# A graph network in two layers on one Trainium2 core: row factors spread by DMA in place of TensorE, and another order of work where one graph's stage ends

## The edit

- U is no longer split: TensorE turns the fp32 U into four rows of PSUM, ScalarE copies them into four partitions of SBUF (the first rows of `nT`), and four transfers on ScalarE's DMA queue, of 512 KB of writes each, repeat one such row over the 128 partitions of `ub`. `pick`, `split_u`, the eight products per graph and ScalarE's four copies per graph are gone.
- The first weighting of each head waits for its own transfer, and the copy of the first head's numerator waits for all four, since `nT` is written over.
- Weighting 31 of a pass stands ahead of `head(g - 1, 2)` on VectorE.
- h1 is turned into `e_ps[1]` instead of `om_ps`, once VectorE has read turned h there; the fourth head is turned back into `om_ps` instead of `e_ps[1]`.

```diff
@@ -603,11 +596,10 @@
...
         V, U = sb("V", [P, R, H]), sb("U", [P, R, H])

-        rest, hdif = argu, argb[:].rearrange("p r h -> p (r h)")
-        parts = sb("parts", [P, R, 3, H], BF16)
-        uT = sb("uT", [3 * H, N], BF16)
+        hdif = argb[:].rearrange("p r h -> p (r h)")
         qs = [sb(f"qs{i}", [P, N]) for i in range(Q_RING)]
         nT = sb("nT", [E + 1, N])
+        uT = nT[0:H, :]
         nsum, ninv = sb("nsum", [P, R]), sb("ninv", [P, R])
...
@@ -626,24 +618,23 @@
...
         flat = lambda a: a.rearrange("p a n -> p (a n)")
         o_ps = (om_ps[:, 0, :], om_ps[:, 1, :])
-        u_turned = om_ps[0:3 * H, 1, :].bitcast(BF16)
-        spread_in = (n_ps, om_ps, om_ps, om_ps)
-        h1T_in = om_ps
+        u_turned = om_ps[0:H, :, :]
+        h1T_in = e_ps[1]
         ends_turned, tops_all = n_ps[0:2 * H, 0, 0:P], n_ps[:, 1, 0:2 * H]
         low_turned, low_all = e_ps[0][0:1, 0, 0:P], e_ps[0][:, 1, 0:1]
-        head_in = (e_ps[1], e_ps[0], om_ps, e_ps[1])
+        head_in = (e_ps[1], e_ps[0], om_ps, om_ps)
         num = lambda h: head_in[h][:, :, 0:4 * (E + 1)].rearrange("p a (r e) -> p a r e", r=4)
...
         S = {n: ctx.enter_context(nc.semaphore("f_" + n)) for n in (
...
@@ -704,14 +695,14 @@
...
                 last.then_inc(S["hT_psum"], 1)

-            def scores(g, r, do2):
+            def scores(g, r, do1):
                 n = g * R + r
...
                     need(pe, S["hT_ready"], (g + 1) * 2 * C)
                     need(pe, S["ahT_ready"], (g + 1) * 2 * C)
-                if r == 1 and do2:
-                    need(pe, S["head_done"], (g - 1) * H)
+                if r == 1 and do1:
+                    need(pe, S["h1T_ready"], g * C)
                 if r >= 2:
...
@@ -742,7 +733,7 @@
...
                     need(pe, S["h_hi_ready"], g + 1)
                     if do1:
-                        need(pe, S["ub_ready"], g * H)
+                        need(pe, S["ut_ready"], g)
                 need(pe, S["pT_ready"], m + 1)
...
@@ -756,10 +747,10 @@
...
                 last.then_inc(S["o_ready"], 1)

-            def turn_h1(g, c):
+            def turn_h1(g, c, turned=0):
                 if c == 0:
                     need(pe, S["h1_ready"], g + 1)
-                    need(pe, S["head_done"], (g - 1) * H + 3)
+                    need(pe, S["ahT_ready"], turned * 2 * C)
                 else:
...
@@ -786,27 +777,17 @@
...

             def turn_u(g):
-                need(pe, S["parts_ready"], g + 1)
-                for r in range(R):
-                    last = pe.transpose(u_turned[:, r * P:(r + 1) * P], parts[:, r, :, :].rearrange("p k h -> p (k h)"), identb[:])
+                need(pe, S["ex_ready"], g * 3 + 1)
+                for r in range(R):
+                    last = pe.transpose(u_turned[:, r // 4, (r % 4) * P:(r % 4 + 1) * P], U[:, r, :], ident[:])
                 last.then_inc(S["ut_psum"], 1)
-
-            def spread_u(g, h):
-                if h == 0:
-                    need(pe, S["ut_ready"], g + 1)
-                if h >= 2:
-                    need(pe, S["ub_ready"], g * H + h)
-                for half_ in range(2):
-                    last = pe.matmul(spread_in[h][:, half_, :], pick[:, h, :], uT[:, half_ * 512:(half_ + 1) * 512],
-                                     start=True, stop=True)
-                last.then_inc(S["ub_psum"], 1)

...
                 if u == 0:
                     need(pe, S["hb_ready"], g + 1)
-                    need(pe, S["ub_ready"], g * H + 1)
+                    need(pe, S["arg_ready"], g + 1)
                 if j == 0:
...
@@ -823,6 +804,8 @@
...
                 if h == 2:
                     need(pe, S["x1_ready"], tiles)
+                if h == 3:
+                    need(pe, S["head_done"], g * H + 3)
                 for i in range(R):
...
@@ -837,7 +820,7 @@
...
                 for r in range(R):
                     if do0:
-                        scores(g, r, do2)
+                        scores(g, r, do1)
                     if do2 and r == 0:
...
@@ -849,14 +832,9 @@
...
                         if r == 3:
                             turn_u(g - 1)
-                        if r == 4:
-                            spread_u(g - 1, 0)
-                            spread_u(g - 1, 1)
                         if r == 5:
-                            spread_u(g - 1, 2)
                             units(0, 2)
                         if r == 6:
-                            spread_u(g - 1, 3)
                             units(2, EARLY)
...
@@ -871,7 +849,7 @@
...
                         turn_h(g + 1, 1)
                     if do0 and u == TURN1_AT:
-                        turn_h1(g, 0)
+                        turn_h1(g, 0, g + 2 if more else 0)
                     if do1:
...
@@ -958,15 +936,19 @@
...
             def copy_uT(g):
                 need(act, S["ut_psum"], g + 1)
-                act.activation(uT[:], u_turned, ACT.Copy).then_inc(S["ut_ready"], 1)
-
-            def copy_u(g, h):
-                need(act, S["ub_psum"], g * H + h + 1)
-                act.activation(ub[h], flat(spread_in[h][:]), ACT.Copy).then_inc(S["ub_ready"], 1)
+                act.activation(uT, flat(u_turned), ACT.Copy).then_inc(S["ut_ready"], 1)
+
+            def spread_u(g, h):
+
+                need(act, S["ut_ready"], g + 1)
+                act.dma_start(ub[h], uT[h:h + 1, :].unsqueeze(1).broadcast_to([1, P, N])).then_inc(S[f"ub{h}_in"], 16)

...
                 need(act, S["unit_done"], g * UNITS + (h + 1) * R)
                 need(act, S["head_psum"], g * H + h)
+                if h == 0:
+                    for k_ in range(H):
+                        need(act, S[f"ub{k_}_in"], (g + 1) * 16)
                 act.activation(nT[:], flat(n_ps[0:E + 1]), ACT.Copy).then_inc(S["nT_ready"], 1)
...
@@ -984,11 +966,8 @@
...
                         if r == 3:
                             copy_uT(g - 1)
-                        if r == 4:
-                            copy_u(g - 1, 0)
-                            copy_u(g - 1, 1)
-                        if r in (5, 6):
-                            copy_u(g - 1, r - 3)
+                            for h in range(H):
+                                spread_u(g - 1, h)
                     if do0 and 0 < r < R - 1:
...
@@ -1121,7 +1100,7 @@
...
                 dve.tensor_tensor(argb[:], d, highest_d, ALU.subtract)
                 dve.tensor_tensor(argu[:], hw[:, :, D:D + H], highest_d, ALU.add).then_inc(S["arg_step"], 1)
-                need(dve, S["arg_step"], g * 5 + 1)
+                need(dve, S["arg_step"], g + 1)
                 dve.tensor_scalar(argb[:], argb[:], -CAP, None, ALU.max)
...
@@ -1130,23 +1109,10 @@
...
                                          ALU.mult, ALU.max).then_inc(S["good_step"], 1)

-            def split_u(g):
-
-                need(dve, S["ex_ready"], g * 3 + 3)
-                dve.tensor_copy(parts[:, :, 0, :], U[:]).then_inc(S["arg_step"], 1)
-                need(dve, S["arg_step"], g * 5 + 2)
-                dve.tensor_tensor(rest[:], U[:], parts[:, :, 0, :], ALU.subtract).then_inc(S["arg_step"], 1)
-                need(dve, S["arg_step"], g * 5 + 3)
-                dve.tensor_copy(parts[:, :, 1, :], rest[:]).then_inc(S["arg_step"], 1)
-                need(dve, S["arg_step"], g * 5 + 4)
-                dve.tensor_tensor(rest[:], rest[:], parts[:, :, 1, :], ALU.subtract).then_inc(S["arg_step"], 1)
-                need(dve, S["arg_step"], g * 5 + 5)
-                dve.tensor_copy(parts[:, :, 2, :], rest[:]).then_inc(S["parts_ready"], 1)
-
             def weigh(g, p, u):
                 h, j = u // R, u % R
                 if j == 0:
-                    need(dve, S["ub_ready"], g * H + h + 1)
+                    need(dve, S[f"ub{h}_in"], (g + 1) * 16)
                 if u == 0:
...
@@ -1247,8 +1213,6 @@
...
                 if do0:
                     leaky(g, 2)
-                if do1:
-                    split_u(g - 1)
                 if do0:
...
@@ -1317,10 +1281,9 @@
...
                 if more:
                     scale_hT(g + 1, 1, 1)
-                units(30, 31)
+                units(30, 32)
                 if do1:
                     head(g - 1, 2)
-                units(31, 32)
             stats_of_x(0, 0)
             shifted(0, mv0, rstd0, shift0, S["rstd0_ready"], S["sh0_ready"])
             for c in range(C):

```

More of the change, by code:

```diff
@@ L84, in constants @@
         "ones8": sb("ones8", [2 * H, P], F32),
-        "pick": sb("pick", [3 * H, H, P], BF16),
         "wf": sb("wf", [P, C, WF], F32),
     }
-    identb, one, half, ones8, pick, wf = (k[n] for n in ("identb", "one", "half", "ones8", "pick", "wf"))
+    identb, one, half, ones8, wf = (k[n] for n in ("identb", "one", "half", "ones8", "wf"))
     ident, aT, wa, bgb, eps = (k[n] for n in ("ident", "aT", "wa", "bgb", "eps"))
@@ L136, in _ @@
             pool.memset(ones8[:], 1.0).then_inc(filled, 1)
```

(24 more changed lines are left out.)

## What the kernel has to compute

```python
h = relu(layernorm(x))
x = x + L0(h, adj)                        # layer 0: softmax over edges of leaky(h a . h), times h
h = relu(layernorm(x))
h1 = einsum('bnd,hde->bhne', h, W)        # layer 1: 4 heads of 64
weight = mask * (e_src[:, :, :, None] + e_dst[:, :, None, :])
weight = where(adj == 0, NEG, leaky_relu(weight, 0.01))
attention = softmax(weight, axis=-1)
dst = einsum('bhij,bhje->bhie', attention, h1) + bias
out = relu(dst) + h1                      # then a layer norm per head
x = x + out
```

## Baseline

| | before |
|---|---|
| median of three runs | 2143.51 us (2143.34 to 2146.43) |
| profiled execution, its own time | 2140.86 us |
| its span | 2138.9 us |
| TensorE (PE) busy | 1992.8 us, 93% |
| VectorE (DVE) busy | 1757.4 us, 82% |
| ScalarE (ACT) busy | 989.6 us, 46% |
| GpSimd (POOL) busy | 392.0 us, 18% |
| DMA, mean over the span | 48 GB/s |
| chain that ended last | DVE 50%, PE 27%, issue 14% |

### Its profile

How to read it: one execution, slowest core, us unless ns; L and a number is a source line. 1 busy time by engine, 2 the same in 40 slices (tenths; PEclk the granted TensorE clock), 3 DMA queues, 4 the chain that set the end, 5 groups by cost and what they waited for, 6 DMA issues and landing times.

```text
span 2138.9 us, 27609 instructions
## 1 busy us (share of the span) xinstructions
PE 1992.8 (93%) x9613; PEld 1198.7 (56%) x9613; DVE 1757.4 (82%) x3346; ACT 989.6 (46%) x1265; POOL 392.0 (18%) x290
## 2 busy tenths in 40 slices
PE   4889999999999999999999999999999999999984
PEld 3765555665556556555565555566555555655521
DVE  2558889797988979798897978979798897979785
ACT  1654454544545445454545445454454544545310
POOL 2111202222021221202222120222201122120101
PEclk9999999999999999999999999999999999999987
DMA  4211112021111202121030211202111120200000
GB/s 113 71 48 50 30 58 62 21 89 31 60 40 40 79 21 79 30 69 42 20 99 21 69 31 50 69 20 89 31 60 40 38 81 21 79 10 21 1 20 20
DMA packets 168788, 102.89 MB, mean 48 GB/s; under 512 B 4799, under 2 KB 168642, under 8 KB 168642
## 3 DMA queue, kind: packets, MB, share of 16 engines
q1 hardware_dynamic: 168576, 100.94, 15.5%
q10 hardware_dynamic: 66, 0.01, 0.0%
HBM read 84.17 MB, written 16.78 MB: 47 GB/s over the span
## 4 chain that ended last, share of the span: by engine, by line
DVE 50%; PE 27%; issue 14%; ACT 2%; DMA 2%; POOL 2%; DVEq 1%; SPq 0%; POOLq 0%; ACTq 0%
DVE f_qs L1153 22%; PE f_e_ps L721 11%; PE f_n_ps L813 7%; PE f_n_ps L776 4%; DVE f_ahT_pT_lo L1090 3%; DVE f_xs L1097 2%; DVE f_ahT_pT_hi L1090 2%; DVE f_hst L1173 2%; DMA f_adj<-in_adj 2%; DVE f_y L1170 2%; DVE f_y L1166 2%; DVE f_stats L1050 2%; PE f_e_ps L727 2%; DVE f_hT_hs_lo L1058 2%; DVE f_ahT_pT_lo L1059 1%
## 5 line engine op out<-in xcount | busy, mean ns | idle before, releaser
L813 PE MATMUL f_n_ps<-f_qs,f_hb 128*65 128x512 f32 x2048 | 933.0, 596 | 30.2 <-DVE f_qs L1153 25.2
L1153 DVE SCALAR_TENSOR_TENSOR f_qs<-f_ub,f_V,f_mT 128x1024 f32<-128x1024 f32 x512 | 669.6, 1324 | 9.7 <-PE f_n_ps L813 7.5
L813 PEld LDWEIGHTS f_n_ps<-f_qs,f_hb 128*65 128x65 f32 x2048 | 267.0, 138 | 499.3 <-issue 433.0
L919 ACT ACTIVATE f_T<-f_e_ps 128x1024 f32<-128x1024 f32 x128 | 131.0, 1024 | 280.0 <-PE f_e_ps L727 280.0
L1065 DVE CUSTOM_DVE_ANT_0 f_T<-f_e_ps,f_T 128x1024 f32<-128x1024 f32 x128 | 156.2, 1221 | 113.6 <-issue 61.8
L721 PE MATMUL f_e_ps<-f_hT_hs_hi,f_ahT_pT_hi 128*128 128x512 f32 x512 | 236.3, 462 | 5.0 <-DVE f_ahT_pT_lo L1059 5.0
L1355 POOL TENSOR_TENSOR f_hrstd<-f_hvar,half 128x32 f32<-128x32 f32 x16 | 118.4, 7402 | 467.1 <-DVE f_hvar L1188 467.1
L721 PE MATMUL f_e_ps<-f_hT_hs_lo,f_ahT_pT_hi 128*128 128x512 f32 x512 | 201.8, 394 | 0.0
L721 PE MATMUL f_e_ps<-f_hT_hs_hi,f_ahT_pT_lo 128*128 128x512 f32 x512 | 201.6, 394 | 0.0
L1364 POOL TENSOR_SCALAR f_off<-f_adj 128x1024 bf16<-128x1024 uint32 x120 | 151.5, 1263 | 191.5 <-DMA f_adj<-in_adj 155.3
L1351 POOL TENSOR_TENSOR f_idle_p<-one 128x1 f32<-128x1 f32 x96 | 41.3, 430 | 780.7 <-DMA f_adj<-in_adj 780.7
(11 more groups left out here) (142 smaller groups left out, 2632.1 us busy)
## 6 DMA issues: line engine op xcount, KB each, us to landing
f_adj<-in_adj SPq DMA_DIRECT2D x120, 512.0 KB, 3.8
f_xs<-in_x SPq DMA_DIRECT2D x16, 1024.0 KB, 5.7
out<-f_y SPq DMA_DIRECT2D x16, 1024.0 KB, 4.5
f_qs<-in_adj SPq DMA_DIRECT2D x8, 512.0 KB, 6.1
wa<-in_L_gnn_W SPq DMA_DIRECT2D x4, 64.0 KB, 2.2
aT<-in_L_gnn_a SPq DMA_DIRECT2D x4, 1.0 KB, 2.2
attn_rows<-in_L_gnn_a_src ACTq DMA_DIRECT2D x1, 5.0 KB
attn_rows<-in_L_gnn_a_dst ACTq DMA_DIRECT2D x1, 5.0 KB
```

What stands on the lines that cost most here:

```text
L813: last = pe.matmul(n_ps[0:E + 1, half_, :], hb[:, j, h, :], qs[u % Q_RING][:, half_ * 512:(half_ + 1) * 512], start=(j == 0), stop=(j == R ...
L919: act.activation(T[:, r, :], flat(e_ps[r % 2][:]), ACT.Relu, scale=4.0).then_inc(S["pos_ready"], 1)
L1153: dve.scalar_tensor_tensor(qs[u % Q_RING][:], ub[h], V[:, j, h:h + 1], mT[p][:, j, :], ALU.max, ALU.mult)\
```

## On the chip

Slower: a run takes 36.0% more time than it did.

| | before | after |
|---|---|---|
| median of four runs | 2144.97 us (2143.34 to 2148.89) | 2916.34 us (2914.91 to 2921.0) |
| ratio | | 1.360, 95% interval 1.357 to 1.362 |
| span of the profiled execution | 2138.9 us | 2919.2 us |
| mean granted clock of TensorE | 0.985 | 0.848 |

The account below looks back on a forecast made before the run. The prediction took TensorE to bound the first part of a pass and VectorE the second. The turned order (20 us) and TensorE's spared spreading (40 us) gave 2143 - 60, about 2085 us, range 2040 to 2800.

Parts of the forecast that it names:

- The step that failed: At the row transfers: the first lands like the adjacency's 512 KB, in 3.8 us, hidden by one score tile's time.
- The two chances in five: At the row transfers: a slow case, its wording cut from the text, given nearly two chances in five; range reaches 2800 us.
- The gain that was counted for TensorE: Between score tiles, where TensorE binds: no longer spreading the factors gains 2.5 us per pass, 40 us.
- The fp32 turning: Turning U in fp32 on TensorE was to take back a little of the gain; no size given.
- The term that held: At the change of graphs: turning VectorE's order removes TensorE's 1.29 us wait, about 20 us over some 15 passes.

## Afterwards

### Why the prediction was wrong

The prediction was 2085 us, with a range of 2040 to 2800 us, and 0.56 for faster. The kernel took 2916 us, against 2145 us before.

**The main cause.** Each transfer reads one row of 4 KB in one partition 128 times, and one partition gave about 26 GB/s: four transfers of 512 KB are done 79.7 us after the first issue, about 20 us each. With the same transfers from 128 different rows they landed in 4.5 us and the kernel took 2135 us instead of 2916. What limits is where the rows lie: from four neighbouring partitions a transfer took 19.5 us, from four partitions that lie four apart 5.5 us, with the same number of reads of each row.

**The step that failed.** The forecast let the first row land like a 512 KB block of the adjacency, in 3.8 us, so that one score tile would hide it. Bytes alone didn't set the time: 512 KB of the adjacency, spread over 128 partitions, landed in 3.6 us in the kernel after too, and 512 KB from one row in one partition took about 20 us. The first row needed 21.6 us at the least, and the fourth was there after 79.7 us. With 128 different rows as the source the first transfer of a pass did land in 2.9 to 3.9 us, as forecast; but even then the kernel took 2135 us and not 2085.

**The two chances in five.** The prediction gave nearly two chances in five to another way and stretched its range to 2800 us for it. How long a slow transfer would take was the author's estimate, and no row of the kernel before shows it. What the runs showed is about 20 us for each transfer from one row, and some 49 us lost in a pass: the first head's numerator is copied 79.9 us after the first issue, at the mean of 15 passes, against 30.9 us where the same transfers read 128 rows. Without the stalls the kernel takes the 2135 us of that run, not 2085; with 16 x 49 = 784 us it is 2919 us, near the 2916 measured, which is 116 us above the top of the range.

How the loss is divided between the two stalls doesn't matter. The issues held ScalarE, and VectorE behind it, for 18.7 to 34.5 us, and ScalarE's wait before the numerator took the rest, 15.7 to 32.8 us; the sum was 50 to 53 us in every such pass. TensorE's granted clock also fell, from 1.00 (1410 to 1415 us) to 0.50 (1440 to 1445 us), while it stood idle: the first eight products after a stall, at 1404.47 with a mean clock of 0.60, took 6.02 us, eight at 1.00 a little later 3.60 us. What this adds to the time isn't shown apart.

**What sets the pass.** The last landing does, since the copy of the first head's numerator waits for all four. With rows from four neighbouring partitions this copy came 85.2 us after the first issue instead of 79.9, and the kernel took 85 us more, 5.3 us in each of 16 passes, although ScalarE was held about half as long. With that wait taken away the kernel took 2746 us, not the 2525 us expected: the hold at the issue stayed, and TensorE stood still instead, 4.6 to 12.1 us in 12 passes, until the last transfer had ended.

**The gain that was counted for TensorE.** The prediction counted 2.5 us per pass, 40 us, for the eight products that TensorE no longer does. This was wrong even without the slow reads: with transfers that land in 4.5 us, the kernel was 17.6 us slower than the one with the new order alone (2134.6 against 2117.0 us). In the pass looked at, VectorE sets the time from the fifth score tile on, and it waits for ScalarE, which spends 3.48 us on issuing the four transfers at just that place; in the kernel before, its copies of about 1 us each came after the tile. TensorE's saved time turned into a wait of 2.56 us for VectorE. That the issues are the cause is read from the timeline; no run moved them to another engine. The fp32 turning did take back a little: 17.4 us of TensorE over the span in the kernel with 128 rows (L785, 281 ns each), against 10.2 us for the bf16 parts before (L791, 225 ns).

**The term that held.** Weighting 31 ahead of the third head was counted with 20 us, the wait of 1.29 us in each of some 15 passes. Alone, with its PSUM pairs, it made the kernel faster by 30.6 us (2117.0 against 2147.6 us, ratio 0.985 to 0.988). It was sized by the idle time at one place; the scores begin 5.6 us after weighting 30, against 8.8 us in a pass before. Over the span TensorE's idle time ahead of the weighted products fell from 30.2 to 13.5 us, a little less than the 20 us counted, and ahead of turning h1, which wasn't counted, from 19.1 to 12.0 us.

### What to carry to other kernels

Price a transfer by the partitions that it reads and not by its bytes alone (the side that writes was 128 partitions in every run here): a row spread from one partition to 128 went at some 26 GB/s here, 512 KB in about 20 us, where 128 rows took 4.5 us with the landing. Where several transfers follow each other, the last landing is what a wait for all of them costs, here 79.4 to 81.6 us after the first issue, and issuing them is work of the engine that does it, 3.2 to 3.6 us for four even when they are fast. While a wait later in the pass ends with that landing, a shorter stall ahead of it only makes the wait longer (18.74 and 32.79 us in one pass, 26.08 and 24.43 us in another). Work taken off a busy engine is worth only what the chain of waits at that place gives back; ahead of the first weighting it gave nothing (2134.6 us against 2117.0 us).

### What the runs showed of the hardware that was not expected

- Issuing held the engine. With reads from one partition, four issues held ScalarE for 18.7 to 34.9 us: the first two took 0.5 to 0.6 us each, the third 0.6 to 16.2 us and the fourth 16.9 to 17.7 us. With four neighbouring partitions the hold was 13.3 to 15.7 us, with 128 rows 3.2 to 3.6 us. The trace names no reason for the long issues.
- In the kernel without the wait for all four, TensorE stood for 4.6 to 12.1 us in 12 passes, with no wait shown, and went on 2.2 to 2.4 us after a packet of an instruction queue. No such packet had moved since the first issue; they came only as the slow transfers ended, 77 to 79 us after it. That TensorE waited for instructions fits this, but no run tested it.
- The store of the output, issued while the slow reads ran, took 18.3 us to land, at the median, instead of 4.5 us, and 33.6 us with rows from four neighbouring partitions; the adjacency's 512 KB kept a median of 3.6 us in both.
